# A metaformer block on one core: the filter taps of a convolution loaded as sixteen rows and one instead of seventeen

## The edit

Each step's `band` is loaded by two transfers instead of one. The first takes tap rows 0 to 15 into partitions 0 to 111, the second tap row 16 into partitions 112 to 118. Both raise the same semaphore, so ScalarE waits for twice the count.

```diff
                     sp.wait_ge(z_done, NU * (t - BR) + NU)
-                src = bass.AP(vf, g * V_G + (TAP0 + PAD - (MROWS - 1) + BAND_LEAST[s]) * F,
-                              [[F, max(KR)], [V_J, K], [1, BN]])
-                sp.dma_start(band[t % BR][:, :], src).then_inc(band_in[t % BR], 16)
+                at = g * V_G + (TAP0 + PAD - (MROWS - 1) + BAND_LEAST[s]) * F
+                for row, count in ((0, 16), (16, max(KR) - 16)):
+                    src = bass.AP(vf, at + row * F, [[F, count], [V_J, K], [1, BN]])
+                    sp.dma_start(band[t % BR][row * K:(row + count) * K, :], src).then_inc(band_in[t % BR], 16)
...
-                act.wait_ge(band_in[t % BR], (t // BR + 1) * 16)
+                act.wait_ge(band_in[t % BR], (t // BR + 1) * 2 * 16)
```

## What the kernel has to compute

```python
r = relu(batchnorm(einsum('bchw,oc->bohw', x, w1) + b1))       # 16 channels
ker = einsum('bchw,oc->bohw', r, w2) + b2                      # 7*7*16 filter taps per pixel
for i in range(7):
    for j in range(7):
        xs = xp[:, :, i:i + h, j:j + w].reshape(b, G, d, h, w)
        out = out + xs * ker[:, :, i * K + j][:, :, None, :, :]
...
x = x + conv(layernorm_channels(x))
t = t + ffn(layernorm_tokens(t))   # sum over the top 2 of 8 experts: gelu(t @ W1 + b1) @ W2 + b2
```

## Baseline

| | us |
|---|---|
| median of 3 runs | 2219.6 |
| lowest and highest | 2217.13, 2227.45 |
| the profiled execution, its time | 2222.73 |
| its span in the trace | 2220.6 |

### Its profile

One profiled execution on the slowest core, in us unless ns is written; L12 is line 12 of the kernel. 1 busy time (PEld: TensorE's weight loads), 2 busy tenths in 40 slices (PEclk: granted clock), 3 DMA queues, 4 the chain that ended last, 5 costly groups with the idle time before them and its releaser, 6 DMA issues. The chain is left out here.

```text
span 2220.6 us, 31535 instructions
## 1 busy us (share of the span) xinstructions
PE 1889.1 (85%) x9952; PEld 994.1 (45%) x9952; DVE 1527.1 (69%) x2650; ACT 790.2 (36%) x1382; POOL 952.9 (43%) x1019
## 2 busy tenths in 40 slices
PE   7948898979899999999999974409999999999945
PEld 3424454445555455554555544304444444444424
DVE  5646566657788969898788985716666666666634
ACT  4622111112233222323223223305666666665610
POOL 8020000000434422535224447755777777777740
PEclk9978999989999999999999985559999999999976
DMA  9777788788888788877888839236666666666439
GB/s 301 188 182 181 192 190 200 183 203 205 208 216 223 201 219 210 216 211 209 217 216 220 218 99 208 66 93 170 168 163 168 171 173 166 162 166 170 117 126 353
DMA packets 274778, 418.90 MB, mean 189 GB/s; under 512 B 116224, under 2 KB 199204, under 8 KB 251645
## 3 DMA queue, kind: packets, MB, share of 16 engines
q1 hardware_dynamic: 171901, 355.55, 60.7%
q0 software_dynamic: 30112, 32.17, 5.5%
q10 hardware_dynamic: 72608, 29.25, 5.5%
HBM read 337.34 MB, written 89.60 MB: 192 GB/s over the span
## 5 line engine op out<-in xcount | busy, mean ns | idle before, releaser
L958 POOL DMA_INDIRECT token_rows<-gate_rows,gate_index x392 | 414.9, 1058 | 907.9 <-DVE gate_index L1286 794.2
L1164 DVE TENSOR_TENSOR prod<-z_ps,r_all 119x896 f32<-119x896 f32 x512 | 542.9, 1084 | 112.3 <-PE z_ps L1077 93.0
L1480 POOL DMA_INDIRECT mixed<-exp_mix,exp_xt x474 | 480.0, 1013 | 176.0 <-issue 126.5
L1081 PE MATMUL z_ps<-xq,band 112*119 112x448 f32 x1024 | 432.8, 558 | 52.6 <-DVE prod L1164 52.5
L1498 ACT ACTIVATE exp_hid<-exp_h_ps,exp_pack 128x384 f32<-128x384 f32 x632 | 330.1, 574 | 244.2 <-PE exp_h_ps L1534 244.2
L1081 PEld LDWEIGHTS z_ps<-xq,band 112*119 112x119 f32 x1024 | 180.2, 185 | 257.1 <-issue 173.7
L1534 PE MATMUL exp_h_ps<-exp_tok,exp_pack 64*128 64x384 f32 x1264 | 248.2, 511 | 13.3 <-issue 13.1
L990 ACT ACTIVATE ob<-o_ps 128x448 f32<-128x448 f32 x64 | 34.9, 545 | 590.5 <-PE o_ps L1094 586.3
L1542 PE MATMUL exp_y_ps<-exp_hid,exp_pack 128*64 128x384 f32 x1264 | 238.8, 499 | 0.0
L1094 PE MATMUL o_ps<-prod,pick 119*32 119x448 f32 x2048 | 236.3, 554 | 1.1 <-DVE prod L1164 0.3
L1075 PE MATMUL z_ps<-xq_hi,band_hi 119*119 119x448 f32 x512 | 206.3, 403 | 23.5 <-DVE xq_lo L1153 20.6
(11 more groups left out here) (195 smaller groups left out, 1937.0 us busy)
## 6 DMA issues: line engine op xcount, KB each, us to landing
xq<-xs SPq DMA_DIRECT2D x192, 896.0 KB
exp_pack<-packs SPq DMA_DIRECT2D x158, 258.5 KB
exp_xt<-token_rows SPq DMA_DIRECT2D x158, 120.0 KB
xs<-xpad SPq DMA_DIRECT2D x32, 448.0 KB, 5.0
co<-ob ACTq DMA_DIRECT2D x64, 224.0 KB, 15.4
xin<-in_x_dram SPq DMA_DIRECT2D x8, 1568.0 KB, 11.1
merge_yt<-mixed ACTq DMA_DIRECT2D x28, 448.0 KB, 6.0
mixed<-exp_mix,exp_xt POOLq DMA_INDIRECT x474
```

What stands on the lines that cost most here:

```text
L958: pool.indirect_dma_start(out=token_rows[:, :], out_offset=bass.IndirectOffsetOnAxis(ap=index[b % RR][:, j:j + 1], axis=0), in_=rows[b % R ...
L1081: mm = nc.tensor.matmul(zt, band[t % BR][rows_in, at:at + MF], maps, start=True, stop=True)
L1164: nc.vector.tensor_tensor(prod[(NU * t + u) % PR][:, :, :].rearrange("p m (d x) -> p m d x", d=D), z_ps[(NU * t + u) % 3][0:MF, :, 0:CN].r ...
L1480: pool.indirect_dma_start(out=mixed[:, :], out_offset=bass.IndirectOffsetOnAxis(ap=xt[t % XT][:, j, ROW_ID:ROW_ID + 1].bitcast(U32), axis= ...
```

## On the chip

Run time went down by 2.9%.

The kernel with the change takes 2156.24 us in the median of 4 runs (2152.95 to 2159.46), the kernel before 2219.99 (4 runs). The ratio is 0.9708, with a 95% interval of 0.9678 to 0.9737: 3% faster, by 63.8 us, where 2162 had been forecast. The profiled execution takes 2154.0 us with a span of 2151.8; that is 68.8 us of span less than before.

A forecast was written before the change was run, and what follows sets the result against it. One DMA engine, carrying `band` alone, was taken to bound the early steps. Early steps 31, later steps 23 and start 4 sum to 58 us, giving 2162 us, with 2148 to 2189 from the terms' ends.

The forecast's parts named there:

- One engine is the bound at a mean of 78%: Early convolution steps: one DMA engine carrying `band` works the whole 16.87 us, while the mean of 16 is 13.2 us.
- Early steps: First 17 convolution steps: fall from 16.87 towards 14.87 us each, gain 31 us (20 to 34).
- Later steps: 46 convolution steps with gate work: TensorE's 25.4 us wait for the gate's tile shrinks, gain 23 us (10 to 30).
- Start: Convolution's start: first maps split earlier, but `r_all` is next and may be delayed; gain 4 us (0.5 to 8).
- Hidden costs: SyncE, every step: one added issue, 31 to 38 us in all, hidden by its 413.1 us of waiting for TensorE.
- That only the early part gains: Later steps: the gate's loads keep their waits, so only 35 us are gained, 2185 us; chance 0.13.
- the second rival: Later steps: half of TensorE's 23.1 us for products goes too and high ends hold, 84 us, 2136; chance 0.04.
- The third rival: Convolution: full-share stretches are the true limit, or the split stays on one engine; no change, 2215 to 2222 us; chance 0.07.
- The slower case: SyncE: 12.38 us is its own descriptor cost, so the added issue is paid each step, 31 us, 2251; chance 0.05.

The follow-up runs named there:

- The last experiment: Changed kernel, with SyncE waiting for the first two parts of `r_all` already behind the first strip of step 0: 2159.52 us, ratio 0.9696.

## Review

### Why the prediction was right, point by point

**One engine is the bound at a mean of 78%: shown.** Four runs bear on it from different sides. A spare transfer in one piece takes the whole gain back, less of other work on the engine gives the early gain without touching the band, half of the cuts give four fifths of the early gain, and another order of the loads gives nothing. In all three kernels with the old pace (before, spare transfer, other order) no half microsecond of the early steps is without a working engine. The short windows at a share of 0.06 were the rows that told it; the mean share told nothing.

**Early steps.** The forecast was 31 us, with 20 and 34 as its ends; measured 33.1. The steps went to 14.92 us, TensorE's own time in an undisturbed step. The forecast's sum was right, but its picture of 17 steps that are each 2 us too long was not. Two steps, each some 20 us after SyncE issued eight loads of `r_all` (from 221.03 and 308.76), took 24.61 and 23.19 us. That is 18.1 of the 34.0 us over TensorE's time; the other 15 were 1.06 us too long on average (windows of the kernel before from copy to copy, columns as in the earlier trace rows):

```profile
242.32:266.93 24.61, 17.24 (x73) 8.22 (x74) 11.15 (x11) 2.85 (x3) 0.00 (x0) 0.86 0.83 215
329.69:352.88 23.19, 16.69 (x73) 8.17 (x74) 11.15 (x11) 2.85 (x3) 0.00 (x0) 0.85 0.83 209
```

With the change the loads of `r_all` were covered completely, which I had half doubted. It was taking the term as a difference of whole stretches that kept it right. The mean work per engine was given as 13.2 us (0.78 x 16.87), and it is 13.6 over all 17 steps. The first four have a DMA share of 1.02 to 1.06, which I read as catching up after the start; the seven from 322.70 to 426.89 us have 0.78 to 0.84, some 12.2 us of work.

**Later steps.** The forecast was 23 us of TensorE's 25.4 for the gate's tile; measured 27.2. The waits went to 0.4 us, 25.0 less. TensorE's busy time fell by another 10.2 us (781.6 to 771.4) for the same work: its mean clock was 0.98 before and is 1.00 now, because a long wait had been followed by a stretch at half speed. In the kernel before, TensorE waits 9.45 us for the gate's tile until 493.23, and the windows around it show clocks of 0.86, 0.50, 0.65 and 1.00:

```profile
484.00:490.00 6.00, 0.00 (x0) 0.00 (x0) 0.90 (x1) 1.91 (x1) 0.00 (x0) 0.86 1.01 230
490.00:495.00 5.00, 1.77 (x8) 1.78 (x9) 0.00 (x0) 0.00 (x0) 0.00 (x0) 0.50 0.37 93
495.00:500.00 5.00, 5.00 (x17) 3.99 (x18) 1.24 (x2) 1.09 (x3) 0.00 (x0) 0.65 1.03 257
500.00:505.00 5.00, 5.00 (x26) 1.93 (x25) 4.37 (x4) 0.00 (x0) 0.00 (x0) 1.00 1.01 270
```

Against that, TensorE's waits for products rose from 23.1 to 31.4 us, by 8.3, where I had forecast that they stay. 25.0 + 10.2 - 8.3 = 26.9 us, close to the 27.2. So the value of 23 came out near because two amounts that I had left out of it, the clock (which stood in the upper end only) and the longer waits for products, nearly cancel; that is luck. That TensorE waits more for VectorE because it no longer waits for a tile is my reading.

**Start.** This term was mis-sized: 4 us, with 0.5 to 8 as its ends, and measured 6.7. The first copy comes 7.6 us earlier, 0.9 of it because the stage before ended that much earlier in this execution (VectorE's first instruction of the stage is at 148.35 in place of 149.24). So the stage's own gain is 6.7 us. The two parts of it are the first product and the way from there to the next step (first product and TensorE's next step in the changed kernel):

```profile
170.21 3.09 DVE L1165 TENSOR_TENSOR prod<-z_ps,r_all 119x896 f32<-119x896 f32 x3 [8.85 <-ACT r_all L985]
```

```profile
184.43 0.46 PE L1076 MATMUL z_ps<-xq_hi,band_hi 119*119 119x448 f32 x1
```

From the first product to the next step it is 14.2 us in place of 19.2, near the forecast's 13.4. The first product comes 1.8 us earlier, counted from the stage's first `band` load (21.9 us in place of 23.7). I had taken 4 in all for fear that more maps would delay `r_all`, and that is the part that failed: its second part is split 20.8 us after the first `band` load, before 20.5. The last experiment shows that maps beside `r_all` do delay it (12.3 us with one strip beside it). But the maps that SyncE now issues earlier added next to nothing to a delay that was already there. The start also differs between executions: in four runs with every band cut and no added wait the first copy stands 37.3 to 41.2 us after the first `band` load (39.8 in the changed kernel), with the band in one piece 46.5 and 46.2, so the 6.7 us are good to some 2 us.

**Hidden costs.** One issue more per step was taken as hidden by SyncE's wait for TensorE; the run with another one shows it, since its ratio of 0.969 (0.9671 to 0.971) lies in the interval of the change's own (0.9678 to 0.9737). The forecast had the cover from a mean over the whole run, 7.4 us a step. In the early steps before (195 to 482 us, first row) SyncE waited only 14.7 us ahead of its `band` loads. The cover was made by the change, which took the hold-up away (second row, the same window):

```profile
SPq L855 <- PE z_ps L1081: 14.7, 12, 3.0
```

```profile
SPq L855 <- PE z_ps L1082: 201.2, 19, 11.9
```

**The rivals.** That only the early part gains fell with the gate's wait at 0.4 us. The gain is above the forecast (58 us in the sum, 68.8 in the profiled execution, 63.8 in the medians), but not by the way of the second rival: the waits for products, half of which it let go, grew. The third rival, no change because the total is the limit, fell with steps of 14.92 us. The slower case rested on SyncE's 12.38 us being its own cost; it is 0.56 us when the engine isn't full. The Trainium skill (DMA: Bandwidth & Descriptors, Rules for kernel authors) advises against two transfers to disjoint partition halves because both would go over all 16 engines. Here the one transfer in their place had used a single engine (share 0.06), and the measurement decides.

### What to carry to other kernels

Look at DMA in windows shorter than a step: a share of one sixteenth that recurs in each step means that one engine does the work while 15 idle, and a mean of 78% can then be a full engine. Whether it is full is told by the windows in which nothing moves: if there are none, an engine works all the time. The remedy is to cut the transfer so that its rows are spread, and what it brings here is what the fullest engine had beyond TensorE's pace; once that fitted, further relief (half of the maps left out) brought nothing. Here the long issue time of a DMA behind another one was a sign of such a full queue, and moving the transfer to ScalarE's queue moved a hold-up into ScalarE.

### What the runs showed of the hardware that I had not expected

- An engine that issues transfers can be held up in issuing: ScalarE for 41.10 us with three loads of 119 rows each at the start, and later for 9.92 us at a store, in the midst of its other work. That a full queue does it is my reading.
- Loads issued by SyncE slow a set of GpSimd's loads, but not in step with their number: `r_all`'s loads land 5.3 us (median) after their issue with one strip of maps beside them, 9.8 with three, and 9.8 with the next steps' maps as well.
- A long wait of TensorE costs more than itself: with the waits the mean clock of the early steps was 0.97 and of the later ones 0.98, without them 1.00 in both, and TensorE was busy 9.1 and 10.2 us less.
